# A cross-attention and FFN kernel: the third context load and the fourth x load change places in the order of SyncE's transfers

**Trace summary.** How to read it: one execution, slowest core, us unless ns; L and a number is a source line. 1 busy time by engine, 2 the same in 40 slices (tenths; PEclk the granted TensorE clock), 3 DMA queues, 4 the chain that set the end, 5 groups by cost and what they waited for, 6 DMA issues and landing times.

```text
span 493.0 us, 11172 instructions
## 1 busy us (share of the span) xinstructions
PE 458.1 (93%) x4244; PEld 381.6 (77%) x4244; DVE 317.1 (64%) x648; ACT 280.1 (57%) x533; POOL 185.8 (38%) x323
## 2 busy tenths in 40 slices
PE   8684989999999999998988988999999999999996
PEld 3652767878878797886856867999898989898985
DVE  4896668796887968779597575364544454535342
ACT  3441357587776877766488883444444453535352
POOL 3527225277675867734067602020303030303010
PEclk9988889999999999999999999999999999999999
DMA  8988897979778494878900000010101010101001
GB/s 282 307 232 226 253 267 224 254 240 226 193 200 240 152 219 149 209 190 285 248 25 6 2 1 3 1 43 1 43 0 43 0 43 0 43 0 43 11 33 43
DMA packets 28927, 61.36 MB, mean 124 GB/s; under 512 B 5090, under 2 KB 22242, under 8 KB 25314
## 3 DMA queue, kind: packets, MB, share of 16 engines
q1 hardware_dynamic: 28722, 60.74, 44.1%
q10 hardware_dynamic: 162, 0.04, 0.1%
HBM read 42.80 MB, written 17.56 MB: 122 GB/s over the span
## 4 chain that ended last, share of the span: by engine, by line
PE 71%; DVE 11%; POOL 5%; DMA 5%; issue 3%; SPq 2%; ACT 2%; DVEq 0%; POOLq 0%
PE psum L1434 19%; PE psum L1454 19%; PE psum L1243 14%; PE psum L1184 6%; PE psum L1199 4%; DVE neg_max L926 2%; DMA part_scr<-project_mem 2%; PE psum L1220 2%; PE psum L1164 2%; PE psum L1209 2%; DMA odd_stack_mem<-pos_scr 2%; DMA project_mem<-in_down_factors 2%; PE psum L1271 2%; POOL project_mem L678 1%; SPq L543 1%
## 5 line engine op out<-in xcount | busy, mean ns | idle before, releaser
L1130 DVE TENSOR_TENSOR attend_mem<-odd_stack_mem,attend_mem 128x512 fp32r<-128x512 f32 x64 | 50.9, 796 | 79.5 <-ACT attend_mem L902 79.5
L901 ACT ACTIVATE odd_stack_mem<-psum,hid_bias 128x512 f32<-128x512 f32 x64 | 44.0, 687 | 101.8 <-PE psum L1434 100.0
L1434 PE MATMUL psum<-project_mem,value_mem 128*128 128x512 f32 x384 | 99.5, 401 | 2.3 <-issue 1.5
L1454 PEld LDWEIGHTS psum<-attend_mem,attend_mem 128*128 128x128 f32 x768 | 97.7, 191 | 3.8
L1454 PE MATMUL psum<-attend_mem,attend_mem 128*128 128x256 f32 x768 | 99.9, 283 | 0.0
L926 DVE TENSOR_REDUCE neg_max<-psum 128x4 f32<-128x512 f32 x128 | 81.6, 681 | 16.4 <-PE psum L1184 15.6
L1434 PEld LDWEIGHTS psum<-project_mem,value_mem 128*128 128x128 f32 x384 | 70.0, 191 | 16.4 <-issue 1.7
L719 POOL TENSOR_TENSOR odd_stack_mem<-x_all,bias_sum 128x1024 f32<-128x1024 f32 x8 | 19.5, 2434 | 154.3 <-DMA out_x<-odd_stack_mem 135.3
L743 ACT ACTIVATE exps_mem<-psum 128x512 f32<-128x512 f32 x128 | 68.8, 592 | 6.6 <-PE psum L1184 6.5
L1184 PE MATMUL psum<-attend_mem,attend_mem 102*128 102x128 bf16 (+1 forms) x512 | 43.9, 224 | 2.9 <-DVE project_mem L951 1.1
L652 POOL TENSOR_TENSOR project_mem<-project_mem,project_mem 128x512 bf16<-128x512 f32 x32 | 36.8, 1161 | 24.1 <-ACT project_mem L788 24.1
(11 more groups left out here) (116 smaller groups left out, 734.3 us busy)
## 6 DMA issues: line engine op xcount, KB each, us to landing
part_scr<-project_mem SPq DMA_DIRECT2D x32, 384.0 KB, 4.2
attend_mem<-part_scr SPq DMA_DIRECT2D x16, 384.0 KB
odd_stack_mem<-part_scr SPq DMA_DIRECT2D x16, 384.0 KB
x_all<-in_x SPq DMA_DIRECT2D x8, 512.0 KB, 5.9
project_mem<-in_ctx_t SPq DMA_DIRECT2D x8, 512.0 KB, 7.1
attend_mem<-part_scr SPq DMA_DIRECT2D x16, 256.0 KB
odd_stack_mem<-part_scr SPq DMA_DIRECT2D x16, 256.0 KB
out_x<-odd_stack_mem SPq DMA_DIRECT2D x8, 512.0 KB, 2.9
```

The source lines that it names most:

```text
L901: nc.scalar.activation(gf[:, buf], HB[buf], ACT.Gelu, bias=hid_bias[:, c:c + 1])
L1130: nc.vector.tensor_tensor(gl[:, buf], gf[:, buf], gh[:, buf].bitcast(F32), ALU.subtract)\
L1434: last = nc.tensor.matmul(HB[c % HID_BUFS], w[:, k, cols], t[:, k, :], start=(n == 0), stop=(n == 5))
L1454: last = nc.tensor.matmul(Y[b // 2][:, (b % 2) * DM:(b % 2 + 1) * DM], t[:, c % HID_BUFS, tok], w[:, c, :], start=(c == 0 and i == 0 and b ...
```

**Old kernel.**

| | before |
|---|---|
| median of 3 executions | 494.86 us (492.64 to 495.91) |
| the profiled execution | 494.75 us, span 493.0 us |
| TensorE matmul busy | 458.1 us (93% of the span) |
| VectorE busy | 317.1 us (64%) |
| ScalarE busy | 280.1 us (57%) |
| GpSimd busy | 185.8 us (38%) |
| TensorE busy from 45 to 60 us | 11.30 us of 15, granted clock 0.77 |
| TensorE busy from 60 to 75 us | 12.65 us of 15, granted clock 0.89 |
| DMA share from 45 to 60 and from 60 to 75 us | 0.91 and 1.03 |

**Task.**

```
x: (32, 128, 256); ctx: (32, 128, 256); 16 heads of 16
q = layernorm(x) @ W_q.T ; k = ctx @ W_k.T ; v = ctx @ W_v.T
scores = q k^T / 4 - slope[h] * (query_pos - key_pos), masked keys -inf
m = max(scores); e = exp(scores - m); attn = e / (1 + sum(e))
x = x + (attn v) @ W_o.T
h = layernorm(x) @ W_exp + b_exp           # 256 -> 1024
h = butterfly(h, up) ; h = gelu(h + up_bias) ; h = butterfly(h, down)
x = x + h @ W_con + b_con + down_bias
```

**Patch.** Two loads of SyncE's program move. The load of group 2's context (the third) was issued at the end of step -1, ahead of the stores of group 1's query parts; it now stands in step 0, after the first half of group 1's stack (the second stack) and ahead of its second half. There stood the load of group 3's x (the fourth); that now stands after the stack's second half. The waits ahead of the context's load are for the same counts as before.

```diff
                     if value:
                         load_stacks(value, attend, 0)
                     if maxima and not attend:
-                        load_x(project.n + 1, (project.start + 1) % 2)
+                        for half in range(2):
+                            sp.wait_ge(ctx_split[half], project.n)
+                        load_ctx(project.n)
...
                     if value:
                         load_stacks(value, attend, 1)
...
                     g = project
                     if maxima and not attend:
+                        load_x(project.n + 1, (project.start + 1) % 2)
                         store_positions(2, G)
-                    if g and g.start + 1 < G:
+                    if g and g.start + 1 < G and g.start != 1:
                         for half in range(2):
                             wait_apart(sp, ctx_split[half], g.n + 1)
                         load_ctx(g.n + 1)
```

**Forecast.** The prediction took the kernel to be bound by the transfers where the change acts. The score product at 68.7 less 64.78 gave about 4 us later, all passed on; it forecast 498.3 us, range 493.5 to 502.0.

**Outcome.** Change in run time: +0.99%.

The changed kernel took 498.67 us (median of 5 executions, 498.08 to 500.78); the kernel before took 494.86 us (median of 5, 492.64 to 495.91). The ratio is 1.0099, with a 95% interval of 1.0072 to 1.0127: slower by about 4.9 us (0.0099 times 494.86). The two medians alone lie 3.8 us apart, which is 0.77% and inside that interval. The two profiled executions are 6.0 us apart (spans 499.0 and 493.0): that of the changed kernel was its slowest, 2.1 us above its median.

A forecast was written before the change was run, and what follows sets the result against it.

The forecast's parts named there:

- The stack issued 2 us earlier: Group 1's stack: with the context's 512 KB gone from ahead of the stores, its halves are issued an estimated 2 us earlier.
- The context on its way for 10 us, ScalarE 5.5 us late: Context between the stack's halves: issued at about 55.2 us, landing at about 65, against ScalarE taking it at 59.44 before.
- First product of step 1 at 67.7 us, the stack's score product at 68.7: TensorE's step 1: first product follows the late context at about 67.7 us, the new stack's score product at about 68.7.
- About 4 us later, all passed on: Score product of the new stack: 68.7 less 64.78, about 4 us later, all reaching the end through the nearly always busy TensorE.
- The most likely class, within 1%: Whole kernel: time within 1% of the kernel before, chance 0.60; slower by over 1% had 0.35, faster 0.05.
- The x as a mere yardstick for the context: Load between the stack's halves: the old x, issued at 57.18, released VectorE at 67.34, 10 us later; used to time the context.
- Half clock as an extra: TensorE after its idle wait: it may also run its first products at half clock, as before; no size given.
- The other side, a context within 6 us for 493 us: Shortened queue lands the context within 6 us, soon enough for ScalarE; earlier stores remove TensorE's waits: 493 us; no separate chance.

**Why the prediction was right on the time and short on the cause.**

The main cause of the measured 0.99% is that the context lands too late. It was issued at 55.67 us, behind the first half of the stack, in a stretch where the DMA engines are busy all the time (share 1.03 from 60 to 68 us), and landed 9.8 us later. That released ScalarE at 65.53 instead of 59.44, and TensorE, whose next products follow ScalarE's and VectorE's work on the queries behind that context, sat idle for 7.59 us instead of 1.08. Its step 1 began 6.1 us late and kept 5.8 us of that to the fifth step. With the context alone moved the ratio was 1.0079 (1.0048 to 1.0109). With the context issued early enough, behind the stores and ahead of the whole stack, and the x in its old place, the loss was gone: 0.9970 (0.9937 to 1.0004).

A second cause stands behind the first. The x, issued at 61.59 instead of 57.18, released VectorE at 73.55 instead of 67.34. In the trace of the changed kernel that held nobody, as TensorE was later still: step 1 took 29.56 us from its first product to its first output product (with `W_o`), and 29.72 before. Once the context is in time the x is what TensorE comes to wait for: with the x alone moved VectorE was idle for 6.52 us, TensorE for 3.83, and the ratio was 1.0099 (1.0070 to 1.0128).

Point by point:

- **The stack issued 2 us earlier.** Right: 1.7 us (50.84 against 52.55). The rate behind it, 250 GB/s or so, was 260 in the trace of the kernel before from 42 to 55 us.
- **The context on its way for 10 us, ScalarE 5.5 us late.** Right: 9.8 us, and 6.1 us late.
- **First product of step 1 at 67.7 us, the stack's score product at 68.7.** Off in size: 68.80 and 69.71. The prediction took ScalarE at about 65 us and let TensorE follow after 2.7 us instead of the 3.3 before, as a wait for another product would be over. (It spoke of one microsecond, which would have given 67.3 and not 67.7.) No such wait was on the way, before or after. VectorE splits the context ahead of the query parts (from 60.61 us for 1.38 us before, from 66.71 for 1.34 us after), and takes those parts right behind it: 3.29 us before, 3.27 after.
- **About 4 us later, all passed on.** The mechanism was right and the size was low: 4.93 us at that product, and 5.96 us at the first weighing product (exponentials by values), where half clock had added 1.0 us. The 5.8 us were still there four steps later. By the ratio of the executions the loss was 0.99%, about 4.9 us. The forecast of 498.3 us is 3.4 us above the kernel before, half a microsecond less than its own sum, and it gives no reason for that. That the median came to 498.67 us is closer than these terms were. The most likely class, within 1%, was met by a hair.
- **The x as a mere yardstick for the context.** This is what the prediction left out. It used the old x's 10 us on the way to price the context and gave the x's own move, behind another 1.5 MB, no price. Moved alone it left step 1's start at 63.09 us, held VectorE for 6.52 us and cost 0.99%. That the forecast did not suffer is luck: the late context hid the late x.
- **Half clock as an extra.** It was there: after the long wait the granted clock was 0.50 from 66 to 74 us. In the trace of the kernel before it is found, too: TensorE was busy for 0.07 us from 44 to 48 us and ran its next products at 0.50 (46 to 52 us). In its step 1 the clock was still 1.00 at the first products (62 to 64 us) and 0.50 from 66 to 68. Removing the half clock behind the wait brought no gain that can be told from none: with 27 products whose results nothing reads issued into the wait the clock was 1.00 from 60 to 76 us and the first stretch of step 1 took 5.35 us instead of 8.06, but the ratio was 1.0103 (1.0076 to 1.0130), and TensorE's next products waited for VectorE, which the x held until 74.09. In that trace 1.1 us of the 2.7 were left at the first output product.
- **The other side, a context within 6 us for 493 us.** The context was never that fast between the halves: 8.0 to 9.8 us from issue to landing in the five kernels that had it there. Issued behind the stores but ahead of the whole stack, at 45.80 us, it landed after 7.9 us and was in time (ScalarE took it at 59.05). So of the change's idea only this was sound: the stores may go first. It brought no gain that can be told from none, as the stack's wait ended only 0.2 us earlier (64.59 against 64.78) though it was issued 1.7 us earlier.

In the trace of the changed kernel the granted clock was 1.00 from 52 to 64 us, fell while TensorE was idle (0.78 from 64 to 66 us, 0.50 from 66 to 74) and was back at 1.00 from 76 us, after TensorE had been busy since 68.80. Where the unread products filled the wait it stayed at 1.00.

Three things stay open. How much of the late context's cost is that ScalarE takes it ahead of the query parts, and how much the key projection (of the context by `W_k`) needing it itself, isn't settled. With the context alone moved and the query parts taken first the ratio was 1.0046 (1.0022 to 1.0070), against 1.0079 (1.0048 to 1.0109) without; the intervals overlap. How far the two late loads' costs add isn't settled either. By the ratios they don't (0.79% and 0.99% alone, 0.99% together), while in one trace of each the first output product of step 1 came 3.9 and 2.8 us late alone and 5.9 together. Last, why a stack issued 1.7 us earlier lands only 0.2 us earlier wasn't tested by itself. The context had moved behind the stores, but its bytes were still ahead of the stack (issued at 50.87 us, while the context landed at 53.7). Where the context went behind the stack's first half, a stack issued at 50.94 us was there at 63.00 without a wait, which fits.

**What to carry to other kernels.**

Price every load that a reordering touches, also the one that merely makes room: take its time on the way from a neighbour in the same busy stretch, add the bytes now ahead of it, and compare the landing with the moment at which its consumer takes it in program order. When two loads are late at once one can hide the other, so undoing either alone may give back little, as here (a ratio of 1.0099 with both late, 1.0099 and 1.0079 with one); look for the next wait before counting a gain. The 512 KB that ScalarE took early were better issued ahead of the stack's 1.5 MB halves, which were wanted later, than between them (0.9970 against 1.0079).

**What the runs showed of the hardware.**

One load of 512 KB issued between or behind the halves of the stack took 8.0 to 12.2 us from its issue to its landing over all the traces (the context 8.0 to 9.8 us, the x 9.5 to 12.2), while the DMA engines of the changed kernel moved 203 to 385 GB/s in each 2 us of 56 to 74 us; by that rate alone it would be an estimated 1.4 to 2.6 us (0.524 MB over either). That leaves most of the time to what else was under way with it; no run varied its size. And a time of one execution says little at the size of this effect: ten executions of one kernel lay from 495.48 to 500.06 us.
